# Shifting tokens with copies inside on-chip memory in place of two matmuls, with a new order of turns

**Profiler page.** How to read it: one execution, slowest core, us unless ns; L and a number is a source line. 1 busy time by engine, 2 the same in 40 slices (tenths; PEclk the granted TensorE clock), 3 DMA queues, 4 the chain that set the end, 5 groups by cost and what they waited for, 6 DMA issues and landing times.

```text
span 2199.0 us, 44222 instructions
## 1 busy us (share of the span) xinstructions
PE 2055.4 (93%) x14704; PEld 1493.3 (68%) x14704; DVE 1612.4 (73%) x4864; ACT 1034.8 (47%) x2546; POOL 643.7 (29%) x898
## 2 busy tenths in 40 slices
PE   5889998999989999899998999989999999999997
PEld 3467765777657776577766777667776677756776
DVE  5776689567885668856698567985679866888653
ACT  2255634555345643456434564255542556435552
POOL 3333233223332223322233313333123322333221
PEclk8899999999999999999999999999999999999998
DMA  6000010001000010000100001000010000100000
GB/s 204 1 20 32 27 33 1 30 23 37 23 11 20 25 36 23 16 15 25 36 23 20 11 25 47 12 20 11 25 50 9 20 20 26 41 6 20 20 33 17
DMA packets 46593, 60.27 MB, mean 27 GB/s; under 512 B 11964, under 2 KB 28944, under 8 KB 46352
## 3 DMA queue, kind: packets, MB, share of 16 engines
q1 hardware_dynamic: 41744, 53.03, 7.1%
q10 hardware_dynamic: 4608, 4.20, 0.6%
HBM read 19.43 MB, written 4.19 MB: 11 GB/s over the span
## 4 chain that ended last, share of the span: by engine, by line
PE 63%; issue 17%; DVE 13%; POOL 3%; ACT 3%; DMA 0%; POOLq 0%; DVEq 0%; ACTq 0%
PE psum L912 9%; PE psum L811 8%; PE psum L920 5%; PE psum L801 5%; PE psum L878 5%; PE psum L869 4%; PE psum L852 4%; PE psum L665 3%; PE psum L834 3%; PE psum L679 2%; PE psum L818 2%; ACT big L526 2%; PE psum L785 2%; PE psum L714 2%; PE psum L687 1%
## 5 line engine op out<-in xcount | busy, mean ns | idle before, releaser
L912 PE MATMUL psum<-hT,w 128*128 128x128 f32 (+1 forms) x3072 | 399.8, 280 | 1.3 <-ACT hT L526 1.1
L912 PEld LDWEIGHTS psum<-hT,w 128*128 128x128 f32 (+1 forms) x3072 | 351.9, 180 | 46.4 <-issue 26.5
L403 POOL TENSOR_TENSOR rstd<-ve,mhalf 128x1 f32<-128x1 f32 x192 | 112.6, 588 | 774.0 <-DVE ve L951 441.4
L526 ACT ACTIVATE big<-big,gr 128x256 f32<-128x256 f32 (+1 forms) x512 | 293.6, 577 | 18.6 <-DVE gr L1139 14.3
L495 POOL TENSOR_TENSOR zz<-zz,mhalf 128x16 f32<-128x16 f32 x64 | 186.2, 2909 | 207.4 <-DVE zz L1093 207.4
L811 PE MATMUL psum<-wqkv,hT 128*128 128x512 f32 x512 | 236.4, 603 | 1.8 <-ACT V L526 1.8
L526 ACT ACTIVATE big<-psum 128x1024 f32<-128x1024 f32 (+2 forms) x192 | 135.1, 713 | 137.0 <-PE psum L811 81.1
L526 ACT ACTIVATE hT<-psum 128x256 f32<-128x256 f32 x128 | 48.7, 381 | 314.3 <-PE psum L792 284.1
L1133 DVE CUSTOM_DVE_ANT_0 big<-psum,band 128x256 f32<-128x256 f32 (+1 forms) x512 | 187.0, 403 | 11.1 <-issue 11.1
L920 PE MATMUL psum<-w,big 128*128 128x256 f32 (+1 forms) x768 | 193.4, 393 | 0.7 <-DVE big L1191 0.7
L526 ACT ACT_TABLE_LOAD x146 | 187.3, 1283 | 13.9 <-PE psum L696 11.3
(11 more groups left out here) (144 smaller groups left out, 3704.9 us busy)
## 6 DMA issues: line engine op xcount, KB each, us to landing
K<-K SPq DMA_DIRECT2D x64, 256.0 KB, 2.3
V<-V SPq DMA_DIRECT2D x64, 256.0 KB, 2.5
K<-x SPq DMA_DIRECT2D x32, 128.0 KB, 2.4
x<-x SPq DMA_DIRECT2D x32, 128.0 KB, 2.2
out<-V ACTq DMA_DIRECT2D x32, 128.0 KB, 1.7
wqkv<-wqkv SPq DMA_DIRECT2D x2, 1536.0 KB
w<-w SPq DMA_DIRECT2D x2, 1364.0 KB
w<-w SPq DMA_DIRECT2D x2, 640.0 KB
```

The lines of the kernel that those rows point to most:

```text
L403: g.tensor_tensor(rstd[u][:, :], ve[u][:, :], mhalf[:, 0:1], ALU.pow).then_inc(*I(u, name))
L526: return nc.scalar.activation(out_, in_, func, **kw)
L912: ins = mm(S[0:m, c + n * P:c + (n + 1) * P], w1_s[l][:, k, o + j * P:o + j * P + m], hT[u][:, k, 1:P + 1], start=k == 0, stop=k == KD - 1)
```

**Starting point.**

- time, median of 3 runs (lowest, highest): 2199.42 us (2198.47, 2205.74)
- profiled execution: its time, its span: 2201.61 us, 2199.0 us
- granted TensorE clock, mean: 0.975
- TensorE matmul busy: 2055.4 us, 93%
- VectorE busy: 1612.4 us, 73%
- ScalarE busy: 1034.8 us, 47%
- GpSimd busy: 643.7 us, 29%
- chain that ended last: TensorE 63%, issue 17%, VectorE 13%, GpSimd 3%, ScalarE 3%

**Reference program.**

```python
def shift_token(t):
    t1, t2 = jnp.split(t, 2, axis=-1)
    t2 = jnp.pad(t2, ((0, 0), (1, 0), (0, 0)))[:, :-1]
    return jnp.concatenate([t1, t2], axis=-1)

def _layer(x, wqkv, qs, ksc, wo, lg, lb, w1, b1, w2, b2):
    h = shift_token(x)
    ...                                   # q, k, v = h @ wqkv; local attention -> o
    x = x + o @ wo
    h = shift_token(x)                    # the shift that the change is about
    mu = h.mean(-1, keepdims=True)
    var = h.var(-1, keepdims=True)
    h = (h - mu) / jnp.sqrt(var + 1e-05) * lg + lb
    h = h @ w1 + b1
    a, g = jnp.split(h, 2, axis=-1)
    h = a * jax.nn.gelu(g, approximate=False)
    x = x + h @ w2 + b2
    return x

x = x + _layernorm(_L0_attn_ref(_layernorm(x), ...))
x = x + _layernorm(_L0_ffn_ref(_layernorm(x), ...))    # two _layer calls
```

**Patch.** The shift is made by DMAs inside on-chip memory. The shifted half lies in `xs`, 128 columns in the memory of `hT`, which the layer's projections have read by then. SyncE copies the saved last row of the chunk before into row 0 of `xs` (after stage `qk`), and rows 0 to 126 of `X` into rows 1 to 127 (after `x` is written); it then waits for both landings and saves the new last row. VectorE reads `xs` in place of PSUM, takes the statistics of the unshifted half in the turn in which it writes `x`, and waits for both landings in the next. TensorE's stage `xs` is gone, and with it the `shift` matrix. The turn orders of all five engines are new. SyncE has 41 turns in a period where it had 25, TensorE 212 turns where it had 220, GpSimd, ScalarE and VectorE as many as before.

```diff
@@ -49,7 +49,7 @@
 
 PE_STEPS = ["xT", "qT", "kT", "tok", "s1a", "s1b", "cum", "gcT", "o1", "shift", "tok2", "s2a", "s2b", "o2", "cproj",
             *layered(["hT", "v", "qk", "qkT", "sA", "sB", "p0", "p1", "p2", "p3", "rdT", "av", "wo",
-                      "xs", "h2T", "w1g", "w1a", "w1g2", "w1a2", "w2"])]
+                      "h2T", "w1g", "w1a", "w1g2", "w1a2", "w2"])]
 ACT_STEPS = ["XT", "QT", "QmT", "KT", "K2T", "Ktok", "egate", "lnG", "eL", "GcT", "K2tok",
              *layered(["hT", "v", "sq", "qT", "kT", "e0", "e1", "e2", "e3", "p0", "p2", "rdT", "h2T", "gelu", "gelu2"])]
 DVE_STEPS = ["ln0_stats", "ln0_agg", "ln0_eps", "X", "Qm", "bd1", "K2T_1", "K2T",
@@ -75,24 +75,24 @@
 PERIOD = {
-    "sp": "BACBCCCDABDABCDDCDADBAABA",
-    "pool": "BDBCBBACACABDDDDCCCDBBBBCAAACDCBBBAAAACBBAACCDACCCCDACBDADBBBAADADCACDBBDDCCCDDDACBADBBAADDD"
...
+    "sp": "AACBDAAAADDDCCCCBBBBDDDAAADCACCCCADBBDBBB",
+    "pool": "CCDABCDDDDAACDBCABBADBABCDBDAACCBAACDDBCAACCBBBBBADBADDADCACDACBCDABCBDDBACBBACCDDDDABAAAC"
...
 BEGIN = {
-    "sp": {"A": (2, 1), "B": (0, 1), "C": (4, 0), "D": (2, 1)},
-    "pool": {"A": (2, 1), "B": (22, 0), "C": (19, 0), "D": (6, 1)},
-    "act": {"A": (38, 0), "B": (38, 0), "C": (33, 0), "D": (9, 1)},
-    "pe": {"A": (0, 1), "B": (0, 1), "C": (43, 0), "D": (8, 1)},
-    "dve": {"A": (0, 1), "B": (60, 0), "C": (52, 0), "D": (12, 1)},
+    "sp": {"A": (1, 1), "B": (1, 1), "C": (1, 1), "D": (2, 1)},
+    "pool": {"A": (2, 1), "B": (21, 0), "C": (1, 1), "D": (2, 1)},
+    "act": {"A": (38, 0), "B": (35, 0), "C": (38, 0), "D": (3, 1)},
+    "pe": {"A": (0, 1), "B": (47, 0), "C": (0, 1), "D": (2, 1)},
+    "dve": {"A": (2, 1), "B": (55, 0), "C": (62, 0), "D": (2, 1)},
 }
@@ -119,7 +119,7 @@
             return ctx.enter_context(nc.semaphore(name))
 
 
-        ident, shift, tri, ones = (sb(n, P) for n in ("ident", "shift", "tri", "ones"))
+        ident, tri, ones = (sb(n, P) for n in ("ident", "tri", "ones"))
         band = sb("band", 3, P)
         head1 = sb("head1", LPT)
         head4 = sb("head4", LPH)
@@ -179,6 +179,7 @@
         nb, rden = mx, den
         sc = big
         gdot = gcb = OT = hn
+        xs = [b.rearrange("p t n -> p (t n)")[:, 0:P] for b in hT]
         values = [t[:, :, 0:3:2, :] for t in VE]
         qrT = [b[:, 0:INNER].rearrange("p (t n) -> p t n", t=AT) for b in qT]
         rdb = rdT = [b[:, 0:INNER] for b in qT]
@@ -205,13 +206,15 @@
 
         pe_done, act_done = done("pe_done", PE_STEPS), done("act_done", ACT_STEPS)
         dve_done, pool_done = done("dve_done", DVE_STEPS), done("pool_done", POOL_STEPS)
-        x_in, x1_in, stored = ([sem(f"{n}{u}") for u in range(UNITS)] for n in ("x_in", "x1_in", "stored"))
+        x_in, x1_in, xs_in, stored = ([sem(f"{n}{u}") for u in range(UNITS)]
+                                      for n in ("x_in", "x1_in", "xs_in", "stored"))
         kv_kept, row_kept = ([[sem(f"{n}{l}_{u}") for u in range(UNITS)] for l in range(DEPTH)]
                              for n in ("kv_kept", "row_kept"))
         tab_in, tab_made = sem("tab_in"), [sem(f"tab_made{l}") for l in range(DEPTH)]
         w_first, w_rest, made, made2 = (sem(n) for n in ("w_first", "w_rest", "made", "made2"))
         KV_DMAS = 2 * 16
-        MADE2 = 9
+        XS_DMAS = DEPTH * 2 * 16
+        MADE2 = 8
         W_FIRST, W_REST = 16 * 6, 16 * DEPTH * 18
 
         class Prog:
@@ -355,7 +358,13 @@
                     yield
                 elif s == "xs":
 
-                    sp.wait_ge(pe_done[u], at(pe_done, u, f"xs_{l}"))
+                    sp.wait_ge(pe_done[u], at(pe_done, u, f"qk_{l}"))
+                    sp.dma_start(xs[u][0:1, :], row127[l][QUAD * u:QUAD * u + 1, :]).then_inc(xs_in[u], 16)
+                    yield
+                    sp.wait_ge(dve_done[u], at(dve_done, u, f"x_{l}"))
+                    sp.dma_start(xs[u][1:P, :], X[u][0:P - 1, P:D]).then_inc(xs_in[u], 16)
+                    yield
+                    sp.wait_ge(xs_in[u], prog.chunk[u] * XS_DMAS + 32 * (l + 1))
                     sp.dma_start(row127[l][QUAD * u:QUAD * u + 1, :],
                                  X[u][P - 1:P, P:D]).then_inc(row_kept[l][u], 16)
                     yield
@@ -371,7 +380,7 @@ gpsimd
...
-            sel(shift[:, :], [[-1, P]], 1, 1, ALU.not_equal, 1.0)
...
@@ -877,19 +885,6 @@
                     for t in range(AT):
                         ins = mm(S[:, BANK:BANK + D], oT[u][:, t, :], wo_s[l][:, t, :], start=t == 0, stop=t == AT - 1)
                     ins.then_inc(*I(u, f"wo_{l}"))
-                    yield
-                elif s == "xs":
-
-                    pe.wait_ge(dve_done[u], at(dve_done, u, f"x_{l}"))
-                    if again(u):
-                        pe.wait_ge(row_kept[l][u], prog.chunk[u] * 16)
-                    ins = mm(S[:, 0:P], shift[:, :], X[u][:, P:D], start=True, stop=prog.first[u],
-                             skip_group_check=True)
-                    if again(u):
-                        rows = slice(QUAD * u, QUAD * u + 1)
-                        ins = mm(S[0:QUAD, 0:P], ident[rows, QUAD * u:QUAD * (u + 1)], row127[l][rows, :],
-                                 start=False, stop=True, skip_group_check=True)
-                    ins.then_inc(*I(u, f"xs_{l}"))
                     yield
                 elif s == "h2T":
                     pe.wait_ge(dve_done[u], at(dve_done, u, f"hn_{l}"))
@@ -1161,13 +1156,13 @@
                 elif s == "wo":
                     dve.wait_ge(pe_done[u], at(pe_done, u, f"wo_{l}"))
                     v.tensor_tensor(X[u][:, :], X[u][:, :], S[:, BANK:BANK + D], ALU.add).then_inc(*I(u, f"x_{l}"))
+                    dve.wait_ge(dve_done[u], at(dve_done, u, f"x_{l}"))
+                    v.bn_stats(st6[u][:, 0, :], X[u][:, 0:P]).then_inc(*I(u, f"st_a_{l}"))
                     yield
                 elif s == "xs":
-                    dve.wait_ge(pe_done[u], at(pe_done, u, f"xs_{l}"))
-                    dve.wait_ge(dve_done[u], at(dve_done, u, f"x_{l}"))
-                    st, m, sh = st6[u], mv[u], S[:, 0:P]
-                    v.bn_stats(st[:, 0, :], X[u][:, 0:P]).then_inc(*I(u, f"st_a_{l}"))
-                    v.bn_stats(st[:, 1, :], sh).then_inc(*I(u, f"st_b_{l}"))
+                    dve.wait_ge(xs_in[u], prog.chunk[u] * XS_DMAS + 32 * (l + 1))
+                    st, m = st6[u], mv[u]
+                    v.bn_stats(st[:, 1, :], xs[u]).then_inc(*I(u, f"st_b_{l}"))
                     dve.wait_ge(dve_done[u], at(dve_done, u, f"st_b_{l}"))
                     settle(u)
                     v.bn_aggr(m[:, :], st[:, :, :].rearrange("p a b -> p (a b)")).then_inc(*I(u, f"ln_agg_{l}"))
@@ -1175,9 +1170,9 @@
                     v.tensor_scalar(ve[u][:, :], m[:, 1:2], EPS, None, ALU.add).then_inc(*I(u, f"ln_eps_{l}"))
                     yield
                     dve.wait_ge(pool_done[u], at(pool_done, u, f"ln_rstd_{l}"))
-                    r = rstd[u][:, 0:1]
+                    m, r = mv[u], rstd[u][:, 0:1]
                     v.tensor_scalar(hn[u][:, 0:P], X[u][:, 0:P], m[:, 0:1], r, ALU.subtract, ALU.mult)
-                    v.tensor_scalar(hn[u][:, P:D], sh, m[:, 0:1], r,
+                    v.tensor_scalar(hn[u][:, P:D], xs[u], m[:, 0:1], r,
                                     ALU.subtract, ALU.mult).then_inc(*I(u, f"hn_{l}"))
                     yield
                 elif s in ("w1a", "w1a2"):
```

More of the change, by code:

```diff
@@ L77 @@
 PERIOD = {
-    "sp": "BACBCCCDABDABCDDCDADBAABA",
-    "pool": "BDBCBBACACABDDDDCCCDBBBBCAAACDCBBBAAAACBBAACCDACCCCDACBDADBBBAADADCACDBBDDCCCDDDACBADBBAADDD"
[L80 to L88, removed]
+    "sp": "AACBDAAAADDDCCCCBBBBDDDAAADCACCCCADBBDBBB",
+    "pool": "CCDABCDDDDAACDBCABBADBABCDBDAACCBAACDDBCAACCBBBBBADBADDADCACDACBCDACBABCDBDACBBACCDDDDABAAAC"
+          "BC",
+    "act": "AADDACCAADCBACDBCDCBDACDACCCAABBBCABBBDBDBBBDAAACBDCDCADDDAADACAAABCDCBBCDACCBACDADDCBBBBDBB"
+          "ADDCCCDBADCADABCDCDDBABCAADADAACBCACCCBBDACDCBDAABBCBBBABCCBDDDD",
+    "pe": "ADADADCBCCABDBDBCBACDDBDDCDCADCCADCAABDABCAABCABDCABCADBCBDABBAACBDBCBDCDAABBADBCDDAACADBABC"
+          "BDAADADCCBCCABADADABDDCDCDABDBCBDDCBACCBCCBDCDABACDACBCDBDADBBACDBCABDDABCAADACBCBDCCAADCACD"
+          "CBADDBADBACABBCABBCACBCBDCBD",
+    "dve": "BCCCDBDBCDDDAADDADABADCCDCCBCDDCCADBCACBDCBADBCAABCDBDAADCADBDBADCABCBBAABBCCABABACABCCDDBDC"
+          "DDBBAAAADDBADCCCBAADBCBCABABBDBACCAADCDCBBABDBABDACACCDDBBDABDCBDCCACBBBDDDCDDCBADDCBBBDDAAA"
+          "AACCCCDCBAABDADCCABDACCDDCDAACCBBABBACBAACDCDBBCBDBADDBABDBDCAADAACABACC",
 }
 BEGIN = {
[5 rows of a table removed]
[5 rows of a table added]
 }
@@ L373, in _ @@
             g = nc.gpsimd
-            fills = [(ident, 0.0), (shift, 0.0), (tri, 1.0), (ones, 1.0), (mhalf, -0.5), (head1, 1.0), (band, 0.0)]
+            fills = [(ident, 0.0), (tri, 1.0), (ones, 1.0), (mhalf, -0.5), (head1, 1.0), (band, 0.0)]
             fills += [(t, 0.0) for t in (*XT_halo, *x_halo, *acc, *VE, *S1, *S2, *row127)]
@@ L390, in _ @@
```

(4 more changed lines are left out.)

**Predicted.** TensorE was taken to bound the kernel, busy 1623.5 of 1700 us. From 2199.4 us, 40 saved on TensorE and 5 lost in fill and drain gave 2164 us, range 2143 to 2195.

**Effect.** Run time went up by 2.5%.

The changed kernel takes 2255.64 us (median of four, 2255.37 to 2257.66) against 2201.38 us before in the same session: 1.0247 times the time, 95% interval 1.0226 to 1.0267. It is 54 us slower, where 35 us faster had been forecast.

What follows compares the result with a forecast made beforehand.

Steps and rivals of the forecast that it cites:

- the landing: SyncE's new 64 KB copy lands in 2.0 to 2.3 us, between one row (1.7 us) and 256 KB (2.3 us).
- cover by the other threads: In the steady part, three other threads in turn cover most of each thread's chain, longer by about 1.7 us.
- TensorE's saving: Two instructions fewer on TensorE in each of 64 steps, a 0.65 us slot: 40 us, nearly all on the path.
- The new order: A new order of turns moves TensorE's 76.5 us of idle time either way, by perhaps 20 us.
- The other side: Late landings hold VectorE, then TensorE, about 0.8 us more at 64 steps, 50 us: 2214 us; chance of slower 0.13.
- Fill and drain: Where fewer threads run, in fill and drain, 5 us are lost.

**Why the prediction was wrong.**

**The main cause.** The shift copies 127 rows of 512 bytes in one DMA, and this one moves at 22 GB/s, the rate of a single DMA engine (sixteen together gave 397). It lands 4.9 us after its issue, VectorE waits for it in each of the 64 steps, 234.4 us in all, and TensorE is idle 239 us in place of 144. With the same rows in two copies, of 112 and of 15, and every turn as it was, the kernel took 2141.1 us in place of 2255.6 (in sessions in which the kernel before took 2199.9 and 2201.4). So the slow copy costs about 114 us. The Trainium skill, "DMA: Bandwidth & Descriptors", under "Why a DMA increments its semaphore by 16 and not by 1", says that a copy goes to the largest number of engines up to 16 that divides the slowest dimension of its source and of its destination, and gives 127 partitions as a case of one engine. By that rule 64 and 112 rows use 16 engines, 15 rows fifteen, 63 rows nine and 127 rows one. The trace agrees: after the rows have moved, the semaphore that a copy raises by 16 in all rises 16 times for 64 and for 112 rows, fifteen times for 15, nine times for 63 and once for 127, and the rates peak at 239 GB/s for the 112 rows, 164 GB/s for 63 and 22 GB/s for 127.

**The failed step: the landing.** The prediction put the 64 KB copy between one row (1.7 us) and 256 KB (2.3 us) and so at 2.0 to 2.3 us. It went by bytes alone and took for granted that a copy of fewer bytes is no slower. The 256 KB copies have 128 partitions, the new one 127. Copies of 112 and of 15 rows did land about as the estimate had it, in 1.9 and 2.0 us, and so did 63 rows, some 2.05 us after their issue; the copy of 127 rows took 4.9 us.

**The failed step behind it: cover by the other threads.** The prediction held that most of the longer chain is covered by three other threads in the steady part, and so its sum has no term for it. VectorE was not covered in any of 64 steps. It takes its turns in order, and by its turn string 3 of the 8 places in a period have nothing between writing x and the turn that needs the shifted rows, the others one to five turns of other threads. What VectorE waits reaches TensorE only in part, and for a short landing the cover did hold there: against a kernel with the new order and the old matmuls, two copies made VectorE wait 82.5 us more and TensorE stand idle only 20.3 us more (150.4 against 130.1). With the slow copy VectorE waited 134.3 us more still, and TensorE stood idle 88.8 us more. A single copy of 112 rows, which leaves 15 rows out, was waited for 50 times, 55.2 us in all, and that kernel took 2114.5 us (one run): a wait that small is borne.

**TensorE's saving.** Forecast 40 us. Its busy time fell by 40.5 us, and by 42.1 us between two kernels in the same order, with matmuls (2028.2) and with two copies (1986.1). That nearly all of it shortens the path holds only while the landing is short: the times of these two differ by 19 us, 2160.1 and 2141.1, as 20 us of idle time came in its place. With the one copy of 112 rows the time is 46 us below the kernel with matmuls. And the agreement of the 40.5 us is in part luck, as busy time isn't fixed by the work: the same matmuls were busy 28.8 us longer in the changed kernel than with two copies, at a mean granted clock of 0.979 against 0.989. That the kernel before had nearly as much too, 27.2 us against the same work in the new order, let the difference come out at 40.

**The new order.** Allowed for with 20 us of idle time either way, and counted as nothing. With the matmuls put back into it the kernel took 2160.1 us against 2199.9, so the order is worth 40 us, twice the allowance. Idle time fell by 13.5 us, within the allowance; what had been left out is the busy time, 27.2 us less for the same matmuls at a clock of 0.986 in place of 0.975. From the kernel before to the changed one the medians therefore go down by 40 us (the order), down by 19 (two copies for the matmuls) and up by 114.5 (the 127 rows in one copy). These are differences between one kernel and the next, so that they add up to the measured time is no test of them.

**The other side.** The way named for a slower kernel, late landings that hold VectorE and behind it TensorE, is what happened. It was priced at 0.8 us a step and 2214 us; VectorE's stall was 3.7 us a step and TensorE's idle time grew by 95.6 us, 1.5 a step. That the time was 2255.6 and not higher is owed to the better order.

**Fill and drain.** Put at 5 us lost. Outside 400 to 2100 us TensorE was idle 52 us with the matmuls in the new order and 60 us with two copies, which is near it; the windows don't cut the two kernels at the same work, so this is rough.

**What to carry to other kernels.**

Look at a DMA's row count before its bytes: a copy of 127 rows took 3.2 us to move what 112 rows, 12% less, did in 0.45 us; cutting it into 112 and 15 rows gave 114.5 us back. Where engines take turns in a fixed order, a wait for a landing costs what the turns between its cause and its use don't fill, so count these turns in the order before saying that other threads cover it. And when a change comes with a new schedule, put the old operation back into the new one: here a good order, worth 40 us, was hidden beneath a bad copy.

**What the runs showed of the hardware.**

A DMA of 63 rows of 512 bytes peaked at 164 GB/s, one of 64 rows at 184, one of 112 at 239, one of 127 rows stood at 22 all along, its rows moving one behind the other. A copy's semaphore, which it raises by 16 in all, rose 16 times after the rows had moved for 64 and 112 rows, 15 times for 15 rows, nine times for 63 and once for 127; where it was fewer than 16 times, one more rise came before the rows moved. SyncE's issue of a copy took 0.50 to 0.55 us for 64 or 112 rows, 0.65 us for 127, 0.78 us for 63 and 0.84 us for 15. The 63 and the 15 rows were also the second of two copies each time, so which of the two made them dearer isn't shown. Of VectorE's wait at the landing a large part was passed on to TensorE when the landing was slow: 134 us less of it (234.4 to 100.1), with the rows in two copies, came with 89 us less idle time and 29 us less busy time of TensorE. TensorE's busy time for the same 14704 matmuls was 2055.4 us in one order of turns and 2028.2 us in another, at a mean granted clock of 0.975 and 0.986.
